# A graph network's edge loop: placing edges in 300 of 500 columns, with a changed count, copy and product

## The chip, the cores and the metric

The kernel runs on one core of one Trainium2 chip. The metric is the device time of one execution in microseconds, lower is better. The core has a matrix engine (TensorE, PE in the profile), a vector engine (VectorE, DVE), a scalar engine (ScalarE, ACT), GpSimd (POOL), which here issues the gathers, and SyncE (SP), which issues the other DMAs.

## The reference

A graph of 3125 nodes with 128 features and 53125 edges: 25000 drawn pairs in both directions, and a loop at each node. The edges are sorted by receiver (dst). Each has a sender (src), one of eight types, and 16 attributes.

```
dst = concat(d, s, loop); order = argsort(dst, stable)      # src in the same order
x = layernorm(x + L0(x))   # 2 layers: sum over edges of W[type] h[src] at dst, then a GRU cell
x = layernorm(x + L1(x))   # 3 layers: mean per relation (type), residual
x = layernorm(x + L2(x))   # degree-normalised: for each sender, sum of x[dst]
x = layernorm(x + L3(x))   # mean of the attributes at receiver and at sender, then an MLP
```

## The kernel before, in words

Nodes are cut into TB = 25 **sender blocks** of BS = 126 (25 x 126 = 3150 >= 3125, so the last block has 101). Edges are cut into tiles of 128 (one edge a lane) and groups of G = 8 tiles, 1024 edges; there are NG = 52 groups, in 13 passes of four.

**The edge loop** (first_loop on each engine) runs once over the groups, in the order of the receivers. GpSimd gathers the message rows of the edges (msg, L495). TensorE sums them by receiver with a one-hot of receivers as the moving operand (L600), sums types and attributes (L605) and sender blocks (L608) the same way, and computes for each edge its **rank**: how many edges of the same sender block came before (L594, L595). VectorE makes the one-hots (L1228, L1276), turns the rank into a slot (L1259 to L1271), and adds the sums into acc (L1282) and nodes (L1286, L1288). A slot is a lane and a column: lane = (rank >> 2) & 127, chunk = rank >> 9, rest = rank & 3, column = 20 x block + 4 x chunk + rest, of 500. A chunk is thus 512 consecutive edges of one sender block. ScalarE turns the column into a tent function, Abs (L980) then Relu (L984), which is a one-hot over 500 columns, and TensorE multiplies it with the lane's one-hot, which carries the edge's payload, into bank 7 of PSUM (place, L580). TensorE places group g - 1 in its turn for group g. At the end bank 7 holds, by slot, sender and receiver code of each edge.

SyncE loads the tile's types and attributes (mark) behind the counts of four groups before. ScalarE stages the gather's indices two groups ahead (stage, L964).

**Layers 1 to 4** don't gather messages by edge any more. They spread the node rows over the slots (spread_slots, L706, copied on L1000 and stored as chunks), gather 149 windows of chunks (rec) and sum them (L731). **The last gathers** (gmsg, 500 tiles of slots, five a turn) sum rows for the third network (L892), and beside them the attributes are summed by sender: VectorE makes ahi (L1640) and their product with the attributes, aprod (L1646), in two instructions of 208 and 192 columns a tile; ScalarE makes the lanes (L1094, L1099); TensorE multiplies them (L899).

**The general path.** flags holds conditions under which slots can't be used: receivers out of order, too many edges in a sender block (CAP), windows that are too full. judge() reduces them to bad_flag. After each of the layers 1 to 4 and after the last gathers, each engine calls general(k), whose body stands under `with bad(eng)`: it is entered only if bad_flag is 1. It computes the layer's sums from the edges themselves:

```
for g in 52 groups:                  # general(k), all engines
    GpSimd: stage indices, gather 8 tiles (and 8 x 128 weights for k = 2, 3, 4)
    for b in 25 blocks of 128 nodes:
        VectorE: lo = key - 128 b; 8 one-hots gen_1h; TensorE: 8 matmuls into bank 0
        VectorE: acc[block b] += bank 0      # then the next b; buffers are single
```

For k = 1 to 4 it first writes the message table of the layer anew (25 blocks, as at the start of the kernel). For k = 4 a further loop over the groups counts the senders.

Of the kernel before, what the change touches and what calls it, by code (L numbers as in the profile page):

```python
# [14 lines left out]
I32 = mybir.dt.int32  # L15
# [36 lines left out]
NTILE = NQ * 4  # L52
CAP = QS * SPAN
# [30 lines left out]
DST_ROWS, SRC_ROWS, SB_ROWS = slice(32, 32 + TC), slice(64, 64 + A), slice(64, 64 + TB)  # L84
# [42 lines left out]
def graph_kernel(nc, xT_d, dst_rows_d, dst_d, src_d, typ_d, mark_d, w_d, b_d, iota_d, out_d):  # L127
    with ExitStack() as ctx:
# [53 lines left out]
        flags = sb("flags", [P, 5])  # L182
# [11 lines left out]
        with ExitStack() as loop_buffers:  # L194
# [3 lines left out]
            big = one("big", [P, 2, 4096])  # L198
# [12 lines left out]
            mark = one("mark", [P, SUB, G * TC])  # L211
            idx_buf = one("idx_buf", [P, SUB, G], I32)
# [11 lines left out]
        with ExitStack() as slot_buffers:  # L224
# [23 lines left out]
            with ExitStack() as gcn_buffers:  # L248
# [10 lines left out]
                ahi = three("ahi", [P, 2, G * TB])  # L259
# [26 lines left out]
        ROWS = 6144  # L286
        ZERO = 4096
# [72 lines left out]

        def feed(k):
            return x if k == 2 else h
# [17 lines left out]
        def _(eng):  # L380
# [4 lines left out]
            eng.dma_start(flat[0:NG, ROWS:ROWS + GE].bitcast(I32), dst_rows_d).then_inc(q("loaded"), 16)  # L385
# [23 lines left out]
            def layer(k):  # L409
                for i in range(NQ):  # L410
# [4 lines left out]
                    eng.dma_start(x1_d[i * P:(i + 1) * P, 0:cols], xs[:, i % XS, 0:cols])\  # L415
# [14 lines left out]
                if k == 1:  # L430
                    eng.wait_ge(q("inv_ready"), 1)
                    eng.dma_start(inv_d, acc[32:32 + T, 0:NU]).then_inc(q("inv_stored"), 16)
# [19 lines left out]
            with eng.Fori(0, PASSES) as it:  # L452
                for s in range(SUB):

                    eng.wait_ge(q("count_mm"), it * SUB + s + 1)
# [37 lines left out]
        def _(eng):  # L493
# [59 lines left out]
            for g in range(NGG):  # L553
                if g >= MSLOTS:
                    eng.wait_ge(q("gcn_sum"), g - MSLOTS + 1)
                for t in range(GT):
                    c = g * GT + t
# [5 lines left out]
        def _(eng):  # L563
# [13 lines left out]
            def first_loop():  # L577
                def place(slot):
# [3 lines left out]
                    last.then_inc(q("placed"), 1)  # L582

                eng.sem_inc(q("count_mm"), SUB)
                eng.sem_inc(q("placed"), 1)
                eng.wait_ge(q("zeros"), 1)
                mm(ps[:, 7, 0:NTILE], wt("ones"), flat[:, ZERO:ZERO + NTILE], start=True, stop=False, skip_group_check=True)
                with eng.Fori(0, PASSES) as it:
                    for s in range(SUB):
                        g = it * SUB + s  # L590
                        own = sb1h[:, s % 2, :].rearrange("p (b t) -> p b t", t=G + 1)
                        ahead = sb_seen[:, s % 2, :].rearrange("p (b t) -> p b t", t=G + 1)
                        eng.wait_ge(q("sb_known"), g + 1)
                        mm(ps[:, 4 + s % 2, 0:TB * G], wt("before"), own[:, :, 1:G + 1], start=True, stop=False)  # L594
                        mm(ps[:, 4 + s % 2, 0:TB * G], wt("ones"), ahead[:, :, 0:G], start=False, stop=True)\  # L595
                            .then_inc(q("rank_mm"), 1)
                        eng.wait_ge(q("onehot"), g + 1)
                        eng.wait_ge(q(f"gathered_{s}"), (it + 1) * (16 * G))
                        for t in range(G):
                            last = mm(ps[:, s % 2, 0:P], msg[:, s, t, :], onehot[:, s % 2, t, :], start=t == 0,  # L600
                                      stop=t == G - 1)
                        last.then_inc(q("summed"), 1)
                        eng.wait_ge(q("marked"), g + 1)
                        for t in range(G):
                            mm(ps[DST_ROWS, 2 + s % 2, 0:P], mark[:, s, t * TC:(t + 1) * TC], onehot[:, s % 2, t, :],  # L605
                               start=t == 0, stop=t == G - 1)
# [1174 lines left out]
```

## Time and profile before

| what | us |
|---|---|
| median of three runs | 3343.04 (3341.57 to 3364.01) |
| the profiled execution's own time | 3341.46 |
| its span, first to last instruction | 3339.6 |
| tables and start, to about | 98 |
| edge loop, about | 98 to 753 |
| first GRU cell | 753 to 815 |
| layers 1 to 4 | 815 to 2555 |
| last gathers | 2583 to 3270 |

Stages overlap a little at their borders. The mean granted TensorE clock is 0.925 of 2.4 GHz. A fp32 matmul is two records of the profile, so eight matmuls are "x16". A row of the timeline merges neighbours of one line; its second number is the time from the first start to the last end. "idle before" names what released the engine; "issue" is time in which it waited for nothing that the profile shows.

### The profile page before, as it was taken

How to read it: one execution, taken by the hardware profiler on the slowest of the kernel's cores; microseconds unless marked ns; L12 is line 12 of the kernel's file. 1: busy time of each engine (PE TensorE's matmuls, PEld its weight loads, DVE VectorE, ACT ScalarE, POOL GpSimd, SP SyncE). 2: the span in 40 equal slices, each digit the busy share in tenths (PEclk: the TensorE clock that was granted, in tenths of full speed). 3: DMA queues.
4: the chain of work that ended last, by engine and by line, in shares of the span. 5: the costliest groups of instructions: out<-in, count | busy, mean ns of one | idle time of the engine just before them, and what ended most of it. 6: DMA issues, size and time to landing. Idle time of an engine off the chain costs nothing.

```text
span 3339.6 us, 49106 instructions
## 1 busy us (share of the span) xinstructions
PE 2850.3 (85%) x16338; PEld 2325.5 (70%) x16338; DVE 2004.5 (60%) x6739; ACT 1062.1 (32%) x1751; POOL 1544.1 (46%) x1641
## 2 busy tenths in 40 slices
PE   6999999997658998779987799877999877777757
PEld 2666666664658985769987799877998545445445
DVE  5655655655377865837754877434775756555524
ACT  2666766763322113430014300242001223222301
POOL 1666665630115640007630166202662777777771
PEclk9999999999878999999999999999998888888867
DMA  7211111112756651778757777577772222222221
GB/s 249 55 49 50 51 48 50 51 29 57 260 175 199 185 152 27 256 243 241 244 179 253 236 240 236 184 251 243 226 244 83 56 56 58 54 57 57 54 52 29
DMA packets 229114, 460.27 MB, mean 138 GB/s; under 512 B 40681, under 2 KB 95337, under 8 KB 228396
## 3 DMA queue, kind: packets, MB, share of 16 engines
q0 software_dynamic: 76992, 217.59, 23.7%
q1 hardware_dynamic: 151924, 240.14, 22.3%
q8 instruction: 112, 1.84, 0.2%
q14 instruction: 86, 0.70, 0.1%
HBM read 309.93 MB, written 147.65 MB: 137 GB/s over the span
## 4 chain that ended last, share of the span: by engine, by line
PE 55%; DMA 16%; POOL 15%; issue 6%; DVE 4%; ACT 3%; SPq 0%; DVEq 0%; POOLq 0%; ACTq 0%
PE ps L731 20%; POOL gmsg L495 15%; DMA chunks<-xs 14%; PE ps L580 11%; PE ps L717 5%; PE ps L600 3%; PE ps L605 3%; ACT xs L1000 2%; PE ps L608 2%; PE ps L706 2%; DMA rec<-chunks,idx 1%; PE ps L765 1%; PE ps L666 1%; PE ps L750 1%; PE ps L685 1%
## 5 line engine op out<-in xcount | busy, mean ns | idle before, releaser
L495 POOL DMA_INDIRECT rec<-chunks,idx x596 | 583.1, 978 | 923.4 <-DMA chunks<-xs 654.1
L731 PE MATMUL ps<-dhot,rec 128*128 128x168 f32 x4768 | 701.5, 309 | 41.6 <-DMA rec<-chunks,idx 30.7
L731 PEld LDWEIGHTS ps<-dhot,rec 128*128 128x128 f32 x4768 | 695.2, 193 | 46.3 <-issue 32.5
L706 PE MATMUL ps<-hrow,shot 126*128 126x128 f32 x4000 | 515.6, 291 | 183.8 <-ACT xs L1000 146.2
L706 PEld LDWEIGHTS ps<-hrow,shot 126*128 126x128 f32 x4000 | 492.9, 204 | 206.2 <-ACT xs L1000 167.5
L495 POOL DMA_INDIRECT gmsg<-gcn_rows,gcn_idx x500 | 532.2, 1064 | 210.9 <-issue 151.8
L1494 DVE TENSOR_SCALAR dhot<-iota,dcode 128x168 f32<-128x168 f32 x2384 | 566.3, 307 | 63.1 <-PE ps L731 57.9
L495 POOL DMA_INDIRECT msg<-messages,idx_buf x416 | 397.0, 954 | 320.7 <-ACT idx_buf L964 202.9
L1479 DVE TENSOR_SCALAR shot<-srow,lane_no 126x512 f32<-126x512 uint8 x500 | 238.0, 486 | 316.6 <-PE ps L706 252.1
L1000 ACT ACTIVATE xs<-ps 128x512 f32<-128x512 f32 x500 | 287.6, 597 | 427.9 <-DMA chunks<-xs 319.0
L580 PE MATMUL ps<-big,lane1h 128*128 128x500 f32 x848 | 369.3, 589 | 0.0
L980 ACT ACTIVATE tmp<-iota,slot_col 128x500 f32<-128x500 f32 x416 | 256.3, 698 | 224.6 <-DVE slot_col L1271 224.6
L892 PE MATMUL ps<-ghot,gmsg 128*128 128x126 f32 x1000 | 172.0, 334 | 181.1 <-DMA gmsg<-gcn_rows,gcn_idx 176.8
L899 PE MATMUL ps<-aprod,alane 128*128 128x400 f32 x832 | 322.7, 546 | 2.7 <-DVE aprod L1646 2.7
L892 PEld LDWEIGHTS ps<-ghot,gmsg 128*128 128x128 f32 x1000 | 158.4, 241 | 210.4 <-issue 190.7
L580 PEld LDWEIGHTS ps<-big,lane1h 128*128 128x128 f32 x848 | 156.8, 190 | 180.1 <-issue 180.1
L899 PEld LDWEIGHTS ps<-aprod,alane 128*128 128x128 f32 x832 | 173.0, 214 | 127.3 <-issue 33.7
L1646 DVE TENSOR_TENSOR aprod<-ahi,amark 128x208 f32<-128x208 f32 x832 | 235.7, 358 | 1.8
L1009 ACT ACTIVATE acc<-ps,bias 128x252 f32<-128x252 f32 (+1 forms) x39 | 18.0, 462 | 677.6 <-PE ps L720 677.6
L1099 ACT ACTIVATE alane<-tmp,w 128x1024 f32<-128x1024 f32 x52 | 59.7, 1148 | 423.6 <-PE ps L899 423.5
L1667 DVE TENSOR_SCALAR ghot<-iota,gcn_lo 128x126 f32<-128x126 f32 x500 | 109.4, 301 | 133.7 <-PE ps L892 133.4
L984 ACT ACTIVATE big<-tmp,w 128x4000 f32<-128x4000 f32 x52 | 188.8, 3631 | 1.7
(239 smaller groups left out, 2810.0 us busy)
## 6 DMA issues: line engine op xcount, KB each, us to landing
chunks<-xs SPq DMA_DIRECT2D x375, 256.0 KB, 4.6
tmp<-inverse_counts SPq DMA_DIRECT2D x36, 1008.0 KB, 9.8
chunks<-xs SPq DMA_DIRECT2D x125, 258.0 KB, 4.3
srow<-lanes_of_slots SPq DMA_DIRECT2D x100, 320.0 KB, 4.3
messages<-big SPq DMA_DIRECT2D x25, 504.0 KB
rec<-chunks,idx POOLq DMA_INDIRECT x596, 3.9
gmsg<-gcn_rows,gcn_idx POOLq DMA_INDIRECT x500
msg<-messages,idx_buf POOLq DMA_INDIRECT x416
```

The costliest lines, as they stand in the source:

```text
L495: eng.indirect_dma_start(buf, None, table, bass.IndirectOffsetOnAxis(ap=index, axis=0)).then_inc(sem, 16)
L580: last = mm(ps[:, 7, 0:NTILE], lane1h[:, slot, t, :], big[:, slot, t * NTILE:(t + 1) * NTILE], start=False, stop=False, skip_group_check=True)
L706: last = mm(ps[:, STAGE1_BANKS[i % 3], j * P:(j + 1) * P], shot[0:BS, i % SS, j * P:(j + 1) * P], hrow[0:BS, sb_, :], start=True, stop=True)
L731: last = mm(ps[:, 4 + i % 2, (v % 3) * WT:(v % 3 + 1) * WT], rec[:, v % RS, j * P:(j + 1) * P], dhot[:, v % DS, j * WT:(j + 1) * WT], star ...
L892: last = mm(in_chunk(ps[:, b // CB, :], b // CB, b), gmsg[:, g % MSLOTS, t, :], ghot[:, g % 3, t, :], start=c % (4 * QS) == 0, stop=c % (4 ...
L899: last = mm(ps[:, 7, 0:TB * A], alane[:, a % 2, t, :], aprod[:, a % 2, t, :], start=a == 0 and t == 0, stop=a == NG - 1 and t == G - 1)
L980: last = act(away[:, t * NTILE:(t + 1) * NTILE], iota[:, 0:NTILE], ACT.Abs, scale=-1.0, bias=slot_col[:, s, t:t + 1])
L984: act(big[:, s % 2, 0:G * NTILE], away, ACT.Relu, scale=-1.0, bias=wt("ones")[:, 0:1])\
L1000: act(xs[:, i % XS, 0:4 * P], ps[:, STAGE1_BANKS[i % 3], :], ACT.Copy).then_inc(q("x1_evac"), 1)
L1479: vec.tensor_scalar(shot[0:BS, i % SS, :], srow[0:BS, s_ % NS, (i % QS) * SPAN:(i % QS + 1) * SPAN], lane_no1[0:BS], None, ALU.is_equal).t ...
L1494: last = vec.tensor_scalar(dhot[:, v % DS, j * WT:(j + 1) * WT], iota[:, 0:WT], dcode[:, v, j:j + 1], None, ALU.is_equal)
L1646: last = vec.tensor_tensor(aprod[:, a % 2, t, b0 * A:b1 * A].rearrange("p (b a) -> p b a", a=A), hi[:, t, b0:b1].unsqueeze(2).to_broadcast ...
```

## The change

- Columns are laid out by chunk first: column = 100 x chunk + 4 x block + rest. A tile is compared with, and placed in, only NEAR = 300 columns from a start that depends on the pass: 0, 100 or 200 (SEGMENTS). A slot outside these columns gets nothing.
- Occupied slots are counted in slots(), and the count, as two small sums (in sixteens and the rest), goes through flags; judge() sets bad_flag if it is below EDGES = 53125. The condition on CAP goes.
- Types, attributes and sender blocks stand in one buffer, marks (56 columns), and are counted by eight matmuls of one set; VectorE writes the sender blocks' one-hot a second time there, ScalarE copies the attributes, and one addition into nodes takes the place of two. SyncE's loads wait for that copy.
- The layers and the last gathers go over slots in the new order (i % TB; gcn_tile), with the stores of chunks at the old addresses.
- aprod is made by one instruction of 400 columns a tile, and ahi lies in PSUM, bank 6.
- big shrinks to 2 x 2400 columns; rows of receivers and zeros lie in lane1h's buffer.

```diff
+QCOLS = 4 * TB
+NEAR = 3 * QCOLS
+SEGMENTS = ((0, 5), (5, 8), (8, PASSES))
...
+        def near_passes():
+            for at, (p0, p1) in enumerate(SEGMENTS):
+                ends_here = at < len(SEGMENTS) - 1
+                yield p0, p1 - ends_here, [at] * SUB
+                if ends_here:
+                    yield p1 - 1, p1, [at] * (SUB - 1) + [at + 1]
+        def gcn_tile(n):
+            r = n % (4 * QS)
+            return r // 4 * QCOLS + n // (4 * QS) * 4 + r % 4
...
-                        last = mm(ps[:, 7, 0:NTILE], lane1h[:, slot, t, :], big[:, slot, t * NTILE:(t + 1) * NTILE],
+                        last = mm(ps[:, 7, at * QCOLS:at * QCOLS + NEAR], lane1h[:, slot, t, :],
+                                  big[:, slot, t * NEAR:(t + 1) * NEAR],
...
-                        for t in range(G):
-                            mm(ps[DST_ROWS, 2 + s % 2, 0:P], mark[:, s, t * TC:(t + 1) * TC], onehot[:, s % 2, t, :],
-                        for t in range(G):
-                            last = mm(ps[SB_ROWS, 2 + s % 2, 0:P], own[:, :, t + 1], onehot[:, s % 2, t, :],
+                            eng.wait_ge(q("attr_kept"), g + 1 + SUB)
+                            for t in range(G):
+                                last = mm(ps[COUNT_ROWS, 2 + s % 2, 0:P], marks[:, s % 2, t, :], onehot[:, s % 2, t, :],
...
+                            eng.wait_ge(q(f"mark_loaded_{s}"), (it + 1) * 16)
+                            eng.wait_ge(q("count_mm"), g + (SUB - 1))
+                            act(marks[:, s % 2, :, MT + T:], by_group(mark[:, s, :], TC)[:, :, T:], ACT.Copy)\
+                                .then_inc(q("attr_kept"), 1)
...
-                            last = act(away[:, t * NTILE:(t + 1) * NTILE], iota[:, 0:NTILE], ACT.Abs, scale=-1.0,
+                                last = act(away[:, t * NEAR:(t + 1) * NEAR], iota[:, ats[s] * QCOLS:ats[s] * QCOLS + NEAR], ACT.Abs, scale=-1.0,
...
-                        st.do(vec.scalar_tensor_tensor(out=rank_f[:, 1, :], in0=rank_i[:, 2, :], scalar=4.0,
+                        st.do(vec.scalar_tensor_tensor(out=rank_f[:, 1, :], in0=rank_i[:, 2, :], scalar=float(QCOLS),
-                        vec.scalar_tensor_tensor(out=slot_col[:, s, :], in0=src_sb[:, tiles], scalar=4.0 * QS,
+                        vec.scalar_tensor_tensor(out=slot_col[:, s, :], in0=src_sb[:, tiles], scalar=4.0,
...
+                st.did(vec.tensor_scalar(none_f, src1_i, 0.0, None, ALU.is_gt))
...
+                st.do(vec.tensor_reduce(ok_f[:], none_f, AX.X, ALU.add))
+                st.do(vec.tensor_copy(placed_i[:, 0:1], ok_f[:]))
+                st.did(vec.tensor_scalar(placed_i[:, 1:2], placed_i[:, 0:1], 4, None, ALU.arith_shift_right))
+                st.did(vec.tensor_scalar(placed_i[:, 2:3], placed_i[:, 0:1], 15, None, ALU.bitwise_and))
+                st.settle()
+                st.did(vec.tensor_copy(flags[:, 4:6], placed_i[:, 1:3]))
...
-                st.do(vec.tensor_reduce(bad_f[:], ps[:, 6, 256:261], AX.X, ALU.max))
+                st.did(vec.tensor_reduce(bad_f[:], ps[:, 6, 256:260], AX.X, ALU.max))
+                st.did(vec.tensor_copy(bad_code[:], ps[:, 6, 261:262]))
+                st.settle()
+                st.do(vec.scalar_tensor_tensor(out=ok_f[:], in0=ps[:, 6, 260:261], scalar=16.0, in1=bad_code[:],
+                                               op0=ALU.mult, op1=ALU.add))
+                st.do(vec.tensor_scalar(bad_code[:], ok_f[:], float(EDGES), None, ALU.is_lt))
+                st.do(vec.tensor_tensor(bad_f[:], bad_f[:], bad_code[:], ALU.max))
...
-                hi = by_group(ahi[:, a % 2, :], TB)
+                hi = by_group(ps[:, 6, P:P + G * TB], TB)
...
-                    for b0, b1 in ((0, 13), (13, TB)):
-                        last = vec.tensor_tensor(
...
+                    last = vec.tensor_tensor(by_group(aprod[:, a % 2, t, :], A), over_tiles(hi[:, t, :], A),
+                                             over_lanes(attrs[:, t, :], TB), ALU.mult)
```

The same loops and waits stand around these lines; ScalarE's loop is written out as five loops over near_passes(), TensorE's as three over SEGMENTS.

## Rows read from the trace of the kernel before

**Rows 1.** The page: span, busy us (share of the span) and instructions of each engine

```profile
span 3339.6 us, 49106 instructions
...
PE 2850.3 (85%) x16338; PEld 2325.5 (70%) x16338; DVE 2004.5 (60%) x6739; ACT 1062.1 (32%) x1751; POOL 1544.1 (46%) x1641
```

**Rows 2.** Stages: start:end, length, busy PE PEld DVE ACT POOL, granted clock, DMA

```profile
15.00:64.00 49.00, 45.08 (x107) 19.35 (x105) 26.08 (x48) 17.52 (x32) 0.00 (x0) 1.00 0.84 300
98.00:753.00 655.00, 655.00 (x3501) 441.41 (x3501) 379.98 (x1635) 449.20 (x517) 374.93 (x393) 1.00 0.18 47
2583.00:3270.00 687.00, 504.55 (x1985) 346.44 (x1984) 373.16 (x1409) 171.91 (x442) 532.24 (x500) 0.83 0.24 55
3212.00:3262.00 50.00, 29.39 (x128) 22.78 (x128) 11.82 (x41) 0.00 (x0) 37.73 (x40) 0.53 0.22 53
```

**Rows 3.** TensorE, one group: start, us, engine, line, operation, out<-in, form, count

```profile
306.06 0.50 PE L594 MATMUL ps<-sb1h,w 128*128 128x200 f32 x2
...
306.74 1.95 PE L600 MATMUL ps<-onehot,msg 128*128 128x128 f32 x16
...
311.83 6.97 PE L580 MATMUL ps<-big,lane1h 128*128 128x500 f32 x16
318.64 0.50 PE L594 MATMUL ps<-sb1h,w 128*128 128x200 f32 x2
```

**Rows 4.** Timeline of VectorE, one group, and a pass's turn

```profile
306.94 0.36 DVE L1259 TENSOR_TENSOR rank_prod<-sb1h,ps 128x200 f32<-128x200 f32 x1 [3.56 <-PE ps L595]
...
308.72 0.17 DVE L1271 SCALAR_TENSOR_TENSOR slot_col<-src_sb,rank_f 128x8 f32<-128x8 f32 x1
308.84 2.14 DVE L1276 TENSOR_SCALAR lane1h<-iota,slot_lane,payload 128x128 f32<-128x128 f32 x8
310.89 0.28 DVE L1282 TENSOR_TENSOR acc<-acc,ps 128x128 f32 x1
...
312.94 0.19 DVE L1245 COPY sb1h<-sb_seen 128x25 f32<-128x25 f32 x1 [0.29 <-issue]
...
314.00 1.66 DVE L1228 TENSOR_SCALAR onehot<-iota,dst_lo 128x128 f32<-128x128 f32 x8
...
690.77 0.19 DVE L1245 COPY sb1h<-sb_seen 128x25 f32<-128x25 f32 x1 [0.73 <-issue]
```

**Rows 5.** Timeline of TensorE, last gathers: a burst at either clock

```profile
2822.58 1.28 PE L892 MATMUL ps<-ghot,gmsg 128*128 128x126 f32 x10
...
3207.24 2.47 PE L892 MATMUL ps<-ghot,gmsg 128*128 128x126 f32 x10 [3.62 <-DMA gmsg<-gcn_rows,gcn_idx]
```

**Rows 6.** Last gathers (count, busy us, mean ns, idle); timeline: loop's 1st and 24th

```profile
L495 POOL DMA_INDIRECT gmsg<-gcn_rows,gcn_idx x500 | 532.2, 1064 | 210.9 <-issue 151.8 <-DMA gcn_rows<-yrows 58.2 <-PE ps L892 0.9
...
69.07 1.08 POOL L495 DMA_INDIRECT msg<-messages,idx_buf  x1 [68.62 <-ACT idx_buf L964]
...
98.11 0.94 POOL L495 DMA_INDIRECT msg<-messages,idx_buf  x1 [0.30 <-issue]
```

**Rows 7.** Groups of instructions in the whole span: Abs and Relu on ScalarE

```profile
L980 ACT ACTIVATE tmp<-iota,slot_col 128x500 f32<-128x500 f32 x416 | 256.3, 698 | 224.6 <-DVE slot_col L1271 224.6
...
L984 ACT ACTIVATE big<-tmp,w 128x4000 f32<-128x4000 f32 x52 | 188.8, 3631 | 1.7
...
L1094 ACT ACTIVATE tmp<-iota,src_lo 128x128 f32<-128x128 f32 x416 | 126.4, 386 | 0.0
...
L1099 ACT ACTIVATE alane<-tmp,w 128x1024 f32<-128x1024 f32 x52 | 59.7, 1148 | 423.6 <-PE ps L899 423.5
```

**Rows 8.** Timeline, last gathers: gathers beside the products, then beside ghot

```profile
2812.95 2.46 POOL L495 DMA_INDIRECT gmsg<-gcn_rows,gcn_idx  x1 [0.30 <-issue]
...
2810.08 4.52 DVE L1646 TENSOR_TENSOR aprod<-ahi,amark 128x208 f32<-128x208 f32 x16
...
3203.45 0.94 POOL L495 DMA_INDIRECT gmsg<-gcn_rows,gcn_idx  x1 [0.30 <-issue]
3203.66 1.07 DVE L1667 TENSOR_SCALAR ghot<-iota,gcn_lo 128x126 f32<-128x126 f32 x5 [5.19 <-PE ps L892]
```

More of the change, by code:

```diff
@@ L211, in graph_kernel @@
             mark = one("mark", [P, SUB, G * TC])
+            marks = one("marks", [P, 2, G, MC])
             idx_buf = one("idx_buf", [P, SUB, G], I32)
@@ L582, in place @@
                     last.then_inc(q("placed"), 1)
+                eng.wait_ge(q("zeros"), 1)
                 eng.sem_inc(q("count_mm"), SUB)
                 eng.sem_inc(q("placed"), 1)
[L586 to L598, printed above, removed]
-                        for t in range(G):
[L600 to L603, printed above, removed]
-                        for t in range(G):
-                            mm(ps[DST_ROWS, 2 + s % 2, 0:P], mark[:, s, t * TC:(t + 1) * TC], onehot[:, s % 2, t, :],
-                               start=t == 0, stop=t == G - 1)
-                        for t in range(G):
-                            last = mm(ps[SB_ROWS, 2 + s % 2, 0:P], own[:, :, t + 1], onehot[:, s % 2, t, :],
-                                      start=t == 0, stop=t == G - 1)
-                        last.then_inc(q("count_mm"), 1)
-                        eng.wait_ge(q("tile_ready"), g + 1)
-                        eng.wait_ge(q("lane_ready"), g + 1)
-                        place((s + 1) % 2)
@@ new lines, in first_loop @@
+                mm(ps[:, 7, 0:NTILE], wt("ones"), lanes_flat[:, GE:GE + NTILE], start=True, stop=False, skip_group_check=True)
+                for at, (p0, p1) in enumerate(SEGMENTS):
+                    with eng.Fori(p0, p1) as it:
+                        for s in range(SUB):
+                            g = it * SUB + s
+                            own = sb1h[:, s % 2, :].rearrange("p (b t) -> p b t", t=G + 1)
+                            ahead = sb_seen[:, s % 2, :].rearrange("p (b t) -> p b t", t=G + 1)
+                            eng.wait_ge(q("sb_known"), g + 1)
+                            mm(ps[:, 4 + s % 2, 0:TB * G], wt("before"), own[:, :, 1:G + 1], start=True, stop=False)
+                            mm(ps[:, 4 + s % 2, 0:TB * G], wt("ones"), ahead[:, :, 0:G], start=False, stop=True)\
+                                .then_inc(q("rank_mm"), 1)
+                            eng.wait_ge(q("onehot"), g + 1)
+                            eng.wait_ge(q(f"gathered_{s}"), (it + 1) * (16 * G))
+                            for t in range(G):
+                                last = mm(ps[:, s % 2, 0:P], msg[:, s, t, :], onehot[:, s % 2, t, :], start=t == 0,
+                                          stop=t == G - 1)
+                            last.then_inc(q("summed"), 1)
+                            eng.wait_ge(q("marked"), g + 1)
+                            eng.wait_ge(q("attr_kept"), g + 1 + SUB)
+                            for t in range(G):
+                                last = mm(ps[COUNT_ROWS, 2 + s % 2, 0:P], marks[:, s % 2, t, :], onehot[:, s % 2, t, :],
+                                          start=t == 0, stop=t == G - 1)
+                            last.then_inc(q("count_mm"), 1)
+                            eng.wait_ge(q("tile_ready"), g + 1)
+                            eng.wait_ge(q("lane_ready"), g + 1)
+                            place((s + 1) % 2, at)
@@ L860, in _ @@
             for b in range(TB):
-                last = mm(ps[0:BS, 3, b:b + 1], block_of(nodes, b)[32:32 + T], wt("ones")[32:32 + T, 0:1], start=True,
+                last = mm(ps[0:BS, 3, b:b + 1], block_of(nodes, b)[TYPE_ROWS], wt("ones")[TYPE_ROWS, 0:1], start=True,
                           stop=True)
@@ L966, in first_loop @@
             def first_loop():
[L967 removed]
+                away = tmp_flat[:, 0:G * NEAR]
                 for s in range(AHEAD):
                     stage(s, s)
+                eng.wait_ge(q("zeros"), 1)
+                eng.sem_inc(q("attr_kept"), SUB)
                 all_stored(eng, 0)
                 eng.sem_inc(q("tile_ready"), 1)
[L972 to L986 removed]
@@ L1463, in invert_counts @@
             def invert_counts():
-                rows_ = acc[32:32 + T, 0:NU]
-                st.do(vec.tensor_scalar(rows_, nodes[32:32 + T, 0:NU], 1.0, None, ALU.max))
+                rows_ = acc[TYPE_ROWS, 0:NU]
+                st.do(vec.tensor_scalar(rows_, nodes[TYPE_ROWS, 0:NU], 1.0, None, ALU.max))
                 vec.reciprocal(rows_, rows_).then_inc(q("inv_ready"), 1)
```

102 lines of the change are left out of this document (50 added, 52 removed).

## The prediction, made before the changed kernel was run

> **What bounds the kernel now.** I read the page first. TensorE is busy 85% of the span, GpSimd 46%, VectorE 60%, ScalarE 32% [rows 1]. Such averages mix stages, so next the same sums by stage [rows 2]: in the edge loop (98 to 753 us) TensorE is busy in every microsecond at the full clock (1.00, which is 2.4 GHz); in the last gather stage (2583 to 3270 us) GpSimd is busy 532 of 687 us and nothing else is near full. Third, one group of the edge loop on TensorE [rows 3]: ranks 306.06, sums 306.74, counts to 311.83, placing until the next group's ranks at 318.64. The period is 12.58 us, and 6.81 of it is placing.
>
> **The part of the change that sets the time.** The new kernel places a tile in 300 of 500 columns, so it must know beforehand in which chunks of a sender block the tile's edges fall. An edge's chunk is its rank among the edges of its sender block, divided by 512, and the chunk is the hundred in its column (100 x chunk + 4 x block + rest). The window starts at column 0 for groups 0 to 18, 100 for groups 19 to 30, and 200 from group 31 on: ScalarE's list changes in the last group of pass 4 and pass 7, and TensorE places a group one turn late, with the same windows. From group 31 on, every edge therefore needs rank 1024 or more.
>
> Blocks hold 126 nodes, but 25 blocks have to cover 3125 nodes, so block 24 has 101. Edges are sorted by receiver, each receiver has 16 drawn edges and its own loop on average (53125 / 3125 = 17). Group 31 begins at edge 31 x 1024 = 31744, receiver 1867; by then a full block has 1867 x 16 x 126 / 3125 = 1204 drawn edges and its own loops, block 24 only 1867 x 16 x 101 / 3125 = 965, and no loops yet. It reaches 1024 in group 33. Counting ranks in the inputs that the reference draws (seed 0), groups 31, 32 and 33 hold 76 edges of block 24 with ranks 948 to 1023: chunk 1, columns 196 to 199, left of the window. No other edge is outside one.
>
> The change provides for this case: slots() now counts the occupied slots and judge() compares the count with 53125. The sum is 53049, so the flag is set, and **all five general passes run on top of the normal path**. In the kernel before the flag is clear: its trace has no instruction of general(). So the forecast is the normal path plus five passes that no row shows; I build these from their parts.
>
> **One general step** (one group of 1024 edges against one block of 128 nodes; 52 x 25 = 1300 a pass). It has single buffers, so it is a chain: loop branch and registers on VectorE, taken as the idle time at the turn of a pass, 0.73 (it is 0.29 inside one) [rows 4]; a small fused operation 0.17 and a wait of 0.06; eight one-hots of 128 columns, 1.66 with one scalar pointer and 2.14 with two [rows 4]; a wait of 0.06; eight matmuls of 128 columns (sixteen records), 1.95 at full clock [rows 3]; then the addition, 0.28 and 0.1 of waits [rows 4]. At full clock that makes 5.01 us, or 5.49 weighted. But TensorE then works 1.95 of 5 us. In the stretch 3212 to 3262, where it runs short bursts between gathers, the clock was granted at 0.53 on the mean, nearly always 1.2 GHz, and the burst of ten records took 2.47 instead of 1.28 us [rows 2, 5]. I take the low level: 1.95 x 2.47 / 1.28 = 3.76, and steps of 6.82 and 7.30 us. Unseen bounds of the step: the gap from 0.29 to 2 us, the clock at either level.
>
> **Per pass.** Before each group's 25 steps GpSimd gathers eight tiles, with nothing beside it (the buffer is freed after the last step): 8 x 1.26 = 10.1 [rows 6], two copies, waits and landing some 3.4, so 13.5 us; in the weighted passes eight gathers of the weights more, 23.5 us. Passes 1 and 5 (unweighted): 1300 x 6.82 + 52 x 13.5 = 9.57 ms each. Passes 2 to 4: 1300 x 7.30 + 52 x 23.5 = 10.71 ms each. To this come four message tables, 49 us each as at the start [rows 2], some 15 us of index arithmetic a pass, and in pass 4 a counting loop of 52 x 6 us: 0.6 ms. Sum 19.1 + 32.1 + 0.6 = 51.8 ms. Clock alone: 1.81 us less a step is 11.8 ms less.
>
> **The normal path under the change,** which runs first in any case.
> - TensorE, a group: 24 matmuls of 128 columns take 311.83 - 306.74 = 5.09, 0.212 each; one of 500 takes 6.81 / 8 = 0.851, so 1.72 ns a column and 0.508 for 300. New: ranks 0.68, 16 x 0.212 (three counts and sums become two sets of eight), 8 x 0.508 = 8.13 us.
> - ScalarE: an Abs of 500 columns takes 256.3 / 416 = 0.616, one of 128 takes 126.4 / 416 = 0.304, so one of 300 0.448 and eight 3.59; Relu 3.63 for 4000 and 1.15 for 1024, so 2.30 for 2400; copies of attributes and indices some 0.5: 6.4 us [rows 7].
> - VectorE: busy 380 us in the loop, 7.3 a group [rows 2]; one addition less (0.28), a comparison of 200 columns more (like rank_prod's product, 0.36 [rows 4]), and some 0.8 of short gaps: 8.2 us.
> - GpSimd: at the start it ran 24 gathers without a wait, 69.07 to 98.11, 1.263 apart [rows 6]. Eight are 10.1 us. So **GpSimd's gathers become the bound** of the loop, not TensorE. What it now waits in a group (12.6 - 10.1 = 2.5 us) goes. Gathers of group 3 can start when ScalarE has finished tile 0, at about 102; 49 groups end at 597, the last lands at 599, and sum, counts and two placings give 610.6 against 753.1: -142 us. Bounds: -228 if GpSimd did not bind, -80 if the loop settles at 11.2 us a group.
> - Counting the slots adds seven small VectorE operations in slots() where all wait: +2 (0 to +3). judge(), the memsets and the new order of the slots (i % 25) lie beside waits for DMA or gathers: 0, at worst +2.
> - The product of attributes: one instruction of 400 columns for two of 208 and 192. VectorE is not the bound there; GpSimd runs its 500 gathers 0.30 apart. But they are not equally long: 0.94 beside the one-hots ghot, up to 2.46 beside the products [rows 8], 0.94 where nothing disturbs [rows 6]. The mean is 1064 ns [rows 6]: 500 x 0.120 = 60 us. The operand ahi moves to PSUM. Beside rank_prod at 306.94, whose product reads PSUM and SBUF [rows 4], the gathers of the loop stay 0.94. I take -55 (-65 to 0).
>
> The Trainium skill (GPSIMD Engine Reference, section 1, Specifications) says that GpSimd shares its SBUF interfaces with VectorE and that they contend when VectorE's instruction has two SBUF inputs or runs in a 2-port mode. By that rule the first cause goes with ahi, as I take it; the one-hots ghot, if they run in a 2-port mode, would go on costing, but the row beside them shows next to nothing [rows 8].
>
> Normal path: the profiled execution took 3341.46 (span 3339.6 [rows 1], 1.6 below the median 3343.04); 3341.46 - 142 + 2 - 55 = 3146 us. **Forecast: 3.15 + 51.8 = 55.0 ms.**
>
> **Rivals.**
> 1. The flag stays clear, and the normal path stands alone: 3146 us, faster by 6%. For it: nothing in the profile; only an error in my reading of rank, window or comparison. Against it: the margin is not small, 965 against 1024 with 76 edges, and one suffices. It decides from rank 1024 in group 31. Chance 0.09.
> 2. The general passes run, but with TensorE at the full clock: 55.0 - 11.8 = 43.2 ms. For it: there is a burst every 5 us without a long pause. Against it: the stretch of [rows 5]. Chance 0.12.
> 3. The passes run and their step is dominated by issue: nested loops, waits against registers, a gap of 2 us or more: 55.0 + 6500 x 1.3 = 63.5 ms. Chance 0.2.
> 4. The flag stays clear and the loop doesn't gain, because the chain through ranks, one-hots and tiles takes the place of TensorE (12 us a group), and the gathers stay long: 3341 - 30 + 2 = 3313 us, within 1%. Chance 0.01.
>
> The forecast itself has 0.58. The range takes in rivals 2 and 3: 40 ms (full clock and the short gap) to 70 ms. Chances: faster by over 1% 0.09, within 1% 0.01, slower by over 1% 0.90; 1% is about what a measurement of this kernel can tell from no change.
>
> **What would show it.** Right: instructions of general() on all engines after each layer; the last gather stage ended by a fifth long stretch; 6500 additions into acc; a clock near 0.5 for nine tenths of the span; in the first 620 us a loop of 10.1 us a group with gathers 0.30 apart and TensorE waiting for them. Wrong: a span of some 3.1 ms and no general instruction. Then the terms -142 and -55 are tested by the loop's period and the mean gather of the last stage.

## The result, and the profile after

The changed kernel takes 51613.5 us (median of ten runs, 51597.7 to 51640.4) against 3345.7 for the kernel before (ten runs, 3340.2 to 3364.0): ratio 15.41, interval 15.38 to 15.44. I forecast 55000 us, range 40000 to 70000, slower with 0.90. The general passes run, as forecast; they are 6% cheaper than forecast. The profiled execution took 51629.1.

The page of the changed kernel: span, busy times, the granted clock in 40 slices, and the shares of the chain that ended last.

```profile
span 51627.3 us, 408214 instructions
...
PE 25822.1 (50%) x120752; PEld 23502.1 (46%) x120752; DVE 17790.6 (34%) x71984; ACT 995.3 (2%) x1903; POOL 4718.1 (9%) x5489
...
PEclk9666666766666666766666667666666676666666
...
PE ps L664 44%; DVE gen_1h L1384 15%; DVE gen_1h L1387 8%; DVE acc L1391 4%; POOL gen_msg L514 3%; DVE gen_lo L1379 2%; DVEq L1374 2%; POOL gen_w L514 2%; PE ps L750 1%; DMA chunks<-xs 1%; POOL gmsg L514 1%; DVEq L1391 1%; DMA gen_w<-invers
```

22805 of TensorE's 25822 busy us, and 71% of the chain, are on L664, L1384, L1387 and L1391, lines of general(), of which the trace of the kernel before has no instruction. The clock of the general stretches stands at 6 or 7 tenths.

Its costliest groups (line, engine, operation, tile, count, busy us, mean ns, idle before). L664 is the burst of eight matmuls, L1384 and L1387 make the weighted and the unweighted one-hots, L1391 is the addition. Every count is that of five full passes: 6500 additions = 5 x 52 x 25, with 104000 matmul records = 6500 x 16; 31200 weighted one-hots = 3900 x 8 and 20800 unweighted = 2600 x 8.

```profile
L664 PE MATMUL ps<-gen_1h,gen_msg 128*128 128x128 f32 x104000 | 22805.3, 408 | 25133.6 <-DVE gen_1h L1384 16713.5 <-DVE gen_1h L1387 6991.1 <-DMA gen_msg<-gcn_rows,gen_stage 717.0
...
L1384 DVE TENSOR_SCALAR gen_1h<-iota,gen_lo,gen_w 128x128 f32<-128x128 f32 x31200 | 8347.5, 342 | 170.0
L1387 DVE TENSOR_SCALAR gen_1h<-iota,gen_lo 128x128 f32<-128x128 f32 x20800 | 4311.1, 281 | 93.6
L1391 DVE TENSOR_TENSOR acc<-acc,ps 128x128 f32 x6500 | 1872.5, 288 | 25204.8 <-PE ps L664 25204.8
```

Stretches (start:end, length, busy PE, PEld, DVE, ACT, POOL, granted clock, DMA share, GB/s): the edge loop, a stretch of pass 1 (unweighted), one of pass 2 (weighted), and the last gather stage, which answers to the third line of [rows 2].

```profile
98.00:615.00 517.00, 454.74 (x2676) 373.89 (x2676) 381.66 (x1631) 319.73 (x565) 380.46 (x393) 1.00 0.23 59
2500.00:3500.00 1000.00, 522.99 (x2368) 482.72 (x2368) 312.32 (x1479) 0.00 (x0) 47.31 (x60) 0.61 0.01 3
14000.00:15000.00 1000.00, 447.24 (x2044) 411.91 (x2045) 331.98 (x1279) 0.00 (x0) 82.03 (x96) 0.64 0.01 3
42110.00:42738.00 628.00, 480.68 (x1997) 329.98 (x1997) 342.70 (x993) 172.04 (x442) 473.36 (x499) 0.87 0.27 61
```

The edge loop holds 455 us of TensorE in 517; in the kernel before it was 655 in 655. The last gather stage is 628 us with 473 of GpSimd; it was 687 with 532. So the edits shorten the normal path that runs underneath.

VectorE and TensorE in general steps (start, us, engine, line): two unweighted steps, the turn to the next group, and one weighted step.

```profile
2501.79 2.80 PE L664 MATMUL ps<-gen_1h,gen_msg 128*128 128x128 f32 x16 [2.80 <-DVE gen_1h L1387]
2504.75 0.29 DVE L1391 TENSOR_TENSOR acc<-acc,ps 128x128 f32 x1 [3.01 <-PE ps L664]
2505.48 0.17 DVE L1379 SCALAR_TENSOR_TENSOR gen_lo<-iota,gen_key 128x8 f32 x1 [0.45 <-DVE acc L1391]
2505.69 1.66 DVE L1387 TENSOR_SCALAR gen_1h<-iota,gen_lo 128x128 f32<-128x128 f32 x8
...
2507.40 3.78 PE L664 MATMUL ps<-gen_1h,gen_msg 128*128 128x128 f32 x16 [2.80 <-DVE gen_1h L1387]
2511.33 0.29 DVE L1391 TENSOR_TENSOR acc<-acc,ps 128x128 f32 x1 [3.99 <-PE ps L664]
```

```profile
2517.91 0.29 DVE L1391 TENSOR_TENSOR acc<-acc,ps 128x128 f32 x1 [3.99 <-PE ps L664]
...
2535.08 0.29 DVE L1391 TENSOR_TENSOR acc<-acc,ps 128x128 f32 x1 [14.14 <-PE ps L664]
```

```profile
14014.15 0.29 DVE L1391 TENSOR_TENSOR acc<-acc,ps 128x128 f32 x1 [3.98 <-PE ps L664]
14014.99 0.17 DVE L1379 SCALAR_TENSOR_TENSOR gen_lo<-iota,gen_key 128x8 f32 x1 [0.55 <-DVE acc L1391]
14015.20 2.14 DVE L1384 TENSOR_SCALAR gen_1h<-iota,gen_lo,gen_w 128x128 f32<-128x128 f32 x8
...
14017.39 3.78 PE L664 MATMUL ps<-gen_1h,gen_msg 128*128 128x128 f32 x16 [3.38 <-DVE gen_1h L1384]
14021.32 0.29 DVE L1391 TENSOR_TENSOR acc<-acc,ps 128x128 f32 x1 [3.98 <-PE ps L664]
```

From one addition to the next (L1391) it is 6.58 us: 0.15 behind the last matmul, 0.29 for the addition, 0.45 of branch and registers, 0.17, 1.66 for the one-hots, 3.78 for eight matmuls, and the rest in small waits. TensorE's idle time before its burst is 2.80 us each time. The burst is 3.78 us in one step and 2.80 in another, where eight matmuls at the full clock took 1.95 [rows 3]. The granted clock of the trace takes only its two levels, 1.2 and 2.4 GHz. It goes from the higher to the lower one at 2502.9, in the middle of the 2.80 us burst, and stays there through the bursts after it. Between the 25th addition of a group and the first of the next lie 17.17 us. The weighted step is 7.17 us with the burst at the low level.

### The profile page after: what moved, and what is told of

Read it like the earlier page. It is cut to its first block, busy times and chain, and to the rows that moved or that the text cites. A ratio compares the mean times of both kernels' runs of the same rounds, so it can differ in the third digit from the quotient of the medians.

```text
span 51627.3 us, 408214 instructions
## 1 busy us (share of the span) xinstructions
PE 25822.1 (50%) x120752; PEld 23502.1 (46%) x120752; DVE 17790.6 (34%) x71984; ACT 995.3 (2%) x1903; POOL 4718.1 (9%) x5489
## 4 chain that ended last, share of the span: by engine, by line
PE 48%; DVE 29%; issue 11%; POOL 7%; DVEq 4%; DMA 2%; ACT 0%; POOLq 0%; SPq 0%; ACTq 0%
PE ps L664 44%; DVE gen_1h L1384 15%; DVE gen_1h L1387 8%; DVE acc L1391 4%; POOL gen_msg L514 3%; DVE gen_lo L1379 2%; DVEq L1374 2%; POOL gen_w L514 2%; PE ps L750 1%; DMA chunks<-xs 1%; POOL gmsg L514 1%; DVEq L1391 1%; DMA gen_w<-inverse_counts,gen_stage 1%; DVEq L1379 1%; POOL msg L514 1%
## 5 line engine op out<-in xcount | busy, mean ns | idle before, releaser
L664 PE MATMUL ps<-gen_1h,gen_msg 128*128 128x128 f32 x104000 | 22805.3, 408 | 25133.6 <-DVE gen_1h L1384 16713.5
L664 PEld LDWEIGHTS ps<-gen_1h,gen_msg 128*128 128x128 f32 x104000 | 20996.4, 308 | 26944.7 <-DVE gen_1h L1384 17810.9
L1391 DVE TENSOR_TENSOR acc<-acc,ps 128x128 f32 x6500 | 1872.5, 288 | 25204.8 <-PE ps L664 25204.8
L1384 DVE TENSOR_SCALAR gen_1h<-iota,gen_lo,gen_w 128x128 f32<-128x128 f32 x31200 | 8347.5, 342 | 170.0
L1387 DVE TENSOR_SCALAR gen_1h<-iota,gen_lo 128x128 f32<-128x128 f32 x20800 | 4311.1, 281 | 93.6
L1379 DVE SCALAR_TENSOR_TENSOR gen_lo<-iota,gen_key 128x8 f32 x6500 | 1086.2, 167 | 6840.6 <-DMA gen_w<-inverse_counts,gen_stage 3592.3
L514 POOL DMA_INDIRECT gen_msg<-messages,gen_stage x1664 | 1574.5, 946 | 656.3 <-issue 492.8
L514 POOL DMA_INDIRECT gen_w<-inverse_counts,gen_stage x1248 | 1177.4, 943 | 380.4 <-issue 380.4
L514 POOL DMA_INDIRECT gen_msg<-gcn_rows,gen_stage x416 | 393.8, 947 | 160.8 <-issue 120.0
```

Of the source, the lines that this page charges most:

```text
L514: eng.indirect_dma_start(buf, None, table, bass.IndirectOffsetOnAxis(ap=index, axis=0)).then_inc(sem, 16)
L664: last = mm(ps[:, 0, 0:P], gen_msg[:, t, :], gen_1h[:, t, :], start=t == 0, stop=t == G - 1)
L1379: gst.do(vec.scalar_tensor_tensor(out=gen_lo[:], in0=iota[:, ds(b, 1)].to_broadcast([P, G]), scalar=-float(P), in1=gen_key[:, tiles], op0= ...
L1384: last = vec.tensor_scalar(gen_1h[:, t, :], iota[:, 0:P], gen_lo[:, t:t + 1], gen_w[:, t:t + 1], ALU.is_equal, ALU.mult)
L1387: last = vec.tensor_scalar(gen_1h[:, t, :], iota[:, 0:P], gen_lo[:, t:t + 1], None, ALU.is_equal)
L1391: gst.do(vec.tensor_tensor(acc[:, block_b], acc[:, block_b], ps[:, 0, 0:P], ALU.add))
```

## The experiments

**1. What sets the flag?** My account was: 76 edges of block 24 in groups 31 to 33, left of the third window. Three kernels test it: the window moved, and judge()'s bound on either side of the number.

```diff
-SEGMENTS = ((0, 5), (5, 8), (8, PASSES))
+SEGMENTS = ((0, 5), (5, 9), (9, PASSES))      # e1, and e6
...
-... float(EDGES), None, ALU.is_lt))           # judge()
+... float(EDGES - 76), None, ALU.is_lt))      # e2; e3 has EDGES - 75
```

> The changed kernel with one number altered: the third window (columns 200 to 499) begins at pass 9 (group 35) and not at pass 8 (group 31). Theory: the general passes run only because 76 edges of block 24 in groups 31 to 33 fall left of the window; by group 35 every block is past rank 1024, so the count is 53125, the flag stays clear and the normal path stands alone: 3146 us by the terms of the prediction; with the loop end (615.1) and the gather stage (627 us) that the changed kernel's trace shows, 3341.5 - 138 + 3 - 57 = 3150 us, ratio 0.942. Rival: the count itself is wrong (two small sums, sixteens and rest, or the zeroing of the slots), then the flag stays set and the time stays at 51.6 ms.

> The changed kernel with its windows as they are, and only the bound in judge() lowered from 53125 to 53049; the 76 edges outside the windows are left out of layers 1 to 4 and of the last gathers. Theory: the sum of occupied slots is exactly 53049, the flag stays clear: 3150 us, and no instruction of the general path. Rival, a count lost elsewhere: 51.6 ms.

> As the kernel before it, with the bound one higher, 53050. Theory: 53049 is below it, the flag is set, 51.6 ms. If fewer than 76 edges were lost, this one stays at 3.15 ms. With the bound of 53049 the pair fixes the number of lost edges at 76.

Measured: e1 3191.1 us, ratio 0.9495 (0.9439 to 0.955), the kernel before beside it 3361.8; e2 3183.8 and e3 51646.8, one execution each. The page's first lines of e1 and e2, with no instruction of general() in either:

```profile
span 3189.7 us, 47207 instructions
...
PE 2651.0 (83%) x15506; PEld 2256.5 (71%) x15506; DVE 1980.5 (62%) x6333; ACT 935.5 (29%) x1803; POOL 1496.1 (47%) x1641
```

```profile
span 3182.0 us, 47207 instructions
```

With a bound of 53049 the flag is clear, with 53050 it is set: the sum of occupied slots is 53049, so exactly 76 edges have no slot, and no other condition sets the flag. Moving the third window by four groups brings them all back (e1 keeps the full bound of 53125). The windows are shown to be the cause, and the count by two small sums is exact here. (e2 leaves the 76 edges out of its output; it serves to find the number and is no remedy.) The start of the third window, one pass too early, costs 48.4 ms.

**2. Is the loss the general passes alone?** The kernel before, its flag set by hand in judge():

```diff
-                st.do(vec.tensor_scalar(bad_f[:], bad_f[:], 1.0, None, ALU.min))
+                st.do(vec.tensor_scalar(bad_f[:], bad_f[:], 1.0, None, ALU.max))
```

> The kernel before, with its flag set by hand (min with 1 made a max). Theory: the general passes are the whole loss and have the same price on top of either kernel: the changed kernel took 51629 with a normal path of about 3150, so they cost 48.48 ms, and this one takes 3341 + 48479 = 51.82 ms (51.7 to 51.95). The sum that I predicted for them would give 3341 + 51800 = 55.1 ms. Rival, that the changed kernel's general path is slower for its own reasons (buffers moved): this one below 51.5 ms.

Measured 51827.8 us, one execution, where 51.82 ms was expected. With the kernels of the same chip, the passes cost 51827.8 - 3361.8 = 48466 us on top of the kernel before, and 51646.8 - 3191.1 = 48456 us on top of the changed one (e3 less e1). The new layout of buffers and columns makes them neither slower nor faster by more than these runs can tell.

**3. The clock's term.** I had all bursts at the low level, 3.76 us; the trace shows both levels. To learn what sets the level, TensorE is kept busy while VectorE works:

```diff
                             last.then_inc(q("gen_mm"), 1)
+                            for t in range(G):
+                                mm(ps[:, 7, 0:P], wt("ones"), wt("ident"), start=True, stop=True)
```

> The changed kernel with its general passes, and in each general step eight more matmuls of 128 columns on constants, into an unused bank, behind the eight real ones; the output does not depend on them. They lie beside VectorE's addition and one-hots (2.8 us a step, 3.3 weighted). Theory A: TensorE's bursts are slow because it idles in every step; kept busy, the granted clock rises from 0.65 to nearly 1, a burst of eight takes 1.95 us and a step about 4.9 (5.4 weighted) and not 6.32 (6.87): 6500 x 1.4 = 9 ms less, about 42.5 ms. Theory B: the clock stays where it is, the added matmuls take 2.8 to 3.8 us and stick out behind VectorE's work: steps of 7.0 to 7.5, 55 to 57 ms.

Measured 42618.5 us in one execution: 9.0 ms less, by adding 52000 matmuls. A stretch of pass 1 and one of pass 2 (the granted clock stands before the DMA share), and one step with its filler on TensorE:

```profile
2500.00:3500.00 1000.00, 728.09 (x5926) 693.08 (x5925) 391.35 (x1850) 0.00 (x0) 63.11 (x80) 0.95 0.02 4
14000.00:15000.00 1000.00, 618.08 (x5039) 588.17 (x5039) 407.52 (x1571) 0.00 (x0) 92.58 (x108) 0.92 0.01 3
```

```profile
2500.58 1.95 PE L667 MATMUL ps<-w 128*128 128x128 f32 x16
2500.89 0.29 DVE L1393 TENSOR_TENSOR acc<-acc,ps 128x128 f32 x1 [2.26 <-PE ps L664]
...
2503.55 2.05 PE L664 MATMUL ps<-gen_1h,gen_msg 128*128 128x128 f32 x16 [1.02 <-DVE gen_1h L1389]
...
2505.75 0.29 DVE L1393 TENSOR_TENSOR acc<-acc,ps 128x128 f32 x1 [2.26 <-PE ps L664]
```

The step is 2505.75 - 2500.89 = 4.86 us; the burst of eight real matmuls takes 2.05 us and not 3.78 or 2.80; the clock is granted at 0.95 and 0.92 where it was 0.61 and 0.64. So TensorE's idle time in each step is what held the clock down: with part of it filled (1.02 us before a burst are left of 2.80), the clock is nearly full. This also prices rival 2 of the prediction (43.2 ms, full clock): it came out at 42.6.

**4. The loop's new bound.** The prediction said GpSimd's gathers, not TensorE. Windows of 400 columns put some 1.38 us a group back on TensorE (5.64 - 4.31 = 1.33 measured):

```diff
-NEAR = 3 * QCOLS
-SEGMENTS = ((0, 5), (5, 8), (8, PASSES))
+NEAR = 4 * QCOLS
+SEGMENTS = ((0, 7), (7, PASSES))
```

> The changed kernel with windows of 400 columns (starts 0 and 100, the second from pass 7), which hold every edge. Placing costs 8 x 100 columns more a group: 8 x 100 x 1.72 ns = 1.38 us on TensorE (8.13 to 9.5 us), and some 1.6 us on ScalarE (to 8.0). Theory: GpSimd's gathers at 9.9 to 10.1 us a group are the loop's bound, so the loop ends at the same time, within 5 us (about 620), and the time is its partner's within 10 us. Rival: TensorE is still the bound, then the loop is 52 x 1.38 = 72 us longer, and so is the time.

It ran on one chip with a control and with e1's kernel again (e6), and with a variant on the order of the slots (e7; the loads of lanes, the codes and the degrees follow the same index):

```diff
-                    at = (i % TB * QS + i // TB) * P
+                    at = i * P                                 # SyncE, layer()
...
-                    sb_ = i % TB
-                    if i < TB and sb_ % CB == 0:
+                    sb_ = i // QS                              # TensorE, spread_slots()
+                    if i % QS == 0 and sb_ % CB == 0:
```

> The kernel before, unchanged, for a profile on the same chip as the three kernels after it. The moved window gave 3191 beside a before of 3362 (171 less) where 191 less was expected; its profile lies longer than that of the kernel before by 5.3, 6.4 and 6.1 us in the spreading of layers 2, 3 and 4 (first to last spreading matmul: 164.5, 166.4 and 164.6 before; 169.8, 172.8 and 170.7 there), which was costed at nothing. Theory A, the new order of the slots: here 164 to 167 again. Theory B, that chip: here 170 or more.

> The kernel with the third window moved to pass 9, again, as the partner of the two that follow. Theory A: spreading of layers 2 to 4 at 170 to 173 us while the kernel before has 164 to 167, and a ratio of 0.949. Theory B (the chip): both alike, and a ratio nearer to 0.943.

> The moved window, and the layers go over the slots block by block again, as in the kernel before: consecutive stores lie side by side in DRAM, and the rows are read block by block. The windows and the columns stay. Theory A (the new order costs 5 to 6 us in each of layers 2 to 4): the spreading is back at 164 to 167 us, and the time is 16 to 20 us under its partner's. Theory B: no difference, within 5 us.

Measured: control 3347.1; e6 3166.7, ratio 0.9455 (0.9425 to 0.9485); e7 3168.5, ratio 0.9466 (0.9437 to 0.9496); e8 3158.6, ratio 0.9438 (0.9407 to 0.9469). TensorE in one group, first e6 (300 columns), then e8 (400):

```profile
301.28 4.31 PE L599 MATMUL ps<-big,lane1h 128*128 128x300 f32 x16
305.43 0.50 PE L615 MATMUL ps<-sb1h,w 128*128 128x200 f32 x2
...
307.92 2.02 PE L621 MATMUL ps<-onehot,msg 128*128 128x128 f32 x16 [1.65 <-DMA msg<-messages,idx_buf]
...
311.75 4.31 PE L599 MATMUL ps<-big,lane1h 128*128 128x300 f32 x16
```

```profile
305.11 5.64 PE L599 MATMUL ps<-big,lane1h 128*128 128x400 f32 x16
...
311.27 1.95 PE L621 MATMUL ps<-onehot,msg 128*128 128x128 f32 x16
...
315.03 5.64 PE L599 MATMUL ps<-big,lane1h 128*128 128x400 f32 x16
```

With 300 columns TensorE waits 1.65 us (1.12 in the next group) for the gathered rows; with 400 the wait is gone, filled by the longer placing, and the period is 9.92 us (305.11 to 315.03). The first GRU matmul starts at 618.5 in e6 and at 621.3 in e8: 2.8 us later, not 72. So TensorE isn't the bound. That GpSimd is, its own waits show, first in e6 and then in the control (engine, what it waited for: us in total, times, longest us; 110 to 600 us):

```profile
POOL msg L514 <- issue: 116.1, 381, 0.3
POOL msg L514 <- ACT idx_buf L982: 1.2, 4, 0.3
...
POOL msg L495 <- ACT idx_buf L964: 104.2, 39, 2.9
POOL msg L495 <- issue: 87.9, 273, 1.9
```

From the 25th gather on, none in e6 comes more than 0.3 us behind the one before it, and none in e8; in the control GpSimd waits up to 2.9 us. From the 25th gather to the last, eight take 10.22 us in e6 and 10.20 in e8. TensorE's 9.92 us with 400 columns is just under that: in e8 it runs without a wait until it has worked off the lead that the gathers had at the start (from about the 33rd group the period is up to 10.6). Hardly any more could be put on it for nothing. The hundred columns cost nothing that this measurement can tell, and every edge of these inputs, counted one by one, lies in the windows of 400 wherever from pass 5 to pass 8 the second one begins.

For e7, the layers in the old order of slots: no difference (3168.5 against 3166.7). The spreading of layers 2 to 4 (first to last spreading matmul) is 164.3, 167.4 and 164.1 us in e6, 164.9, 167.4 and 168.2 in e7, and 164.8, 164.0 and 166.4 in the control. The same kernel had 169.8, 172.8 and 170.7 in e1, on another chip, where the kernel before was slower too (3361.8). So the 5 to 6 us a layer belong to that chip or that execution and not to the kernel; there is no profile of the kernel before from that chip to tell the two apart. Theory A fell.

**5. The product of attributes.** The edit joins two things: one instruction for two, and ahi in PSUM for SBUF. On the moved window, each alone and neither:

```diff
-                hi = by_group(ps[:, 6, P:P + G * TB], TB)
+                hi = by_group(ahi[:, a % 2, :], TB)             # e9, e10
-                    last = vec.tensor_tensor(by_group(aprod[:, a % 2, t, :], A), ...
+                    for b0, b1 in ((0, 13), (13, TB)):          # e9, e11
+                        last = vec.tensor_tensor( ...
```

> The moved window with the product of attributes as in the kernel before: two instructions of 208 and 192 columns, ahi in SBUF. Theory: the gathers beside the products are long again, the mean gather is 1064 ns and not 949, and 500 of them, which bound the last gather stage, make it 55 to 58 us longer (about 672 us from the first to the last matmul of the gathered rows, against 614): ratio 0.9455 + 57/3349 = 0.9625. Rival: the shorter stage came from the new order of the slots in gcn_tile(); then the stage stays at 614.

> The moved window, one instruction of 400 columns a tile, but ahi in SBUF. Theory A (what lengthens a gather is that both operands of VectorE's product lie in SBUF): mean gather 1040 to 1070 ns, stage 665 to 675 us. Theory B (the number of products counts, or the gaps between them): 949 ns, stage 614.

> The moved window, two instructions of 208 and 192 columns a tile, but ahi in PSUM. Theory A (two SBUF operands): mean gather 949 ns, stage 614 us. Theory B (number of products): 1064 ns, stage 672.

e10 and e11 were executed once each, e9 and e6 six times.

| kernel | instructions a tile | ahi in | mean gather ns | gather stage us | time us |
|---|---|---|---|---|---|
| e9 | 2 | SBUF | 1083 | 679.8 | 3257.1 |
| e10 | 1 | SBUF | 1012 | 644.5 | 3217.7 |
| e11 | 2 | PSUM | 954 | 617.0 | 3185.9 |
| e6 (another chip) | 1 | PSUM | 948 | 613.8 | 3166.7 |

(The stage is from the first to the last matmul on gathered rows. e9's ratio is 0.9653, 0.9619 to 0.9687.) Gathers beside the products in e9, in e10, and in e11:

```profile
2728.43 4.53 DVE L1683 TENSOR_TENSOR aprod<-ahi,amark 128x208 f32<-128x208 f32 x16
...
2730.20 3.58 POOL L515 DMA_INDIRECT gmsg<-gcn_rows,gcn_idx  x1 [0.30 <-issue]
```

```profile
2719.82 3.97 DVE L1682 TENSOR_TENSOR aprod<-ahi,amark 128x400 f32<-128x400 f32 x8
...
2721.52 1.15 POOL L515 DMA_INDIRECT gmsg<-gcn_rows,gcn_idx  x1 [0.30 <-issue]
```

```profile
2705.36 4.46 DVE L1682 TENSOR_TENSOR aprod<-ps,amark 128x208 f32<-128x208 f32 x16
2706.17 0.95 POOL L514 DMA_INDIRECT gmsg<-gcn_rows,gcn_idx  x1 [0.30 <-issue]
```

With ahi in PSUM the gathers are 0.95 us beside sixteen products as beside eight: the place of the operand is the cause, and with it the number of instructions is worth some 3 us of stage (617.0 against 613.8, on two chips). With ahi in SBUF the number matters as well: a gather beside short products with hardly a gap lasted 3.58 us, until 0.8 us after the products' end; beside products of 400 columns it took 1.15 (the next one too). These are single gathers, and others beside short products took 0.95. Over the whole stage, the gathers in whose first 0.94 us a product runs take 1302 ns on the mean in e9 (190 of them), 1120 in e10 (182) and 952 in e11 (219); the others take 949 to 955. Neither theory alone was right for e10: 1012 lies between. Of the 66 us from e9 to the last row, the operand alone gives 63 (679.8 to 617.0), the single instruction alone 35 (679.8 to 644.5).

## Why the prediction was right, and where its sizes were off

**The flag.** Right, step by step: the block of 101 nodes, its 76 edges with rank under 1024 in groups 31 to 33, the sum of 53049, and judge(). e2 and e3 fix the number, e1 the place. The receiver at which group 31 begins is 1871 and not 1867, and block 24 has 948 edges there and not 965; these were averages, and the count from the inputs, which the forecast rests on, is exact. Rivals 1 and 4 (flag clear) are out.

**Normal path plus five passes.** Right in kind: e4 gives the passes the same price on the other kernel. The sizes follow, with the first and the last addition of the five passes:

```profile
1184.94 0.29 DVE L1391 TENSOR_TENSOR acc<-acc,ps 128x128 f32 x1 [20.88 <-PE ps L664]
```

```profile
9951.48 0.29 DVE L1391 TENSOR_TENSOR acc<-acc,ps 128x128 f32 x1 [3.60 <-PE ps L664]
```

```profile
51546.93 0.29 DVE L1391 TENSOR_TENSOR acc<-acc,ps 128x128 f32 x1 [3.99 <-PE ps L664]
```

Pass 1 is 9951.5 - 1184.9 = 8767 us from addition to addition; pass 5 is 8774, passes 2 to 4 10080, 10075 and 10085. I had 9.57 and 10.71 ms. Together 47.78 ms against 51.2. What is left of 51.63, less a normal path of some 3.15, is 0.70 ms for tables, index arithmetic and the counting loop, where I had 0.6. The difference of 3.4 ms comes from three terms of the sum, each too large:
- **The clock.** "I take the low level", 3.76 us in every step. A step lasts 6.32 us on the mean (6.87 weighted; 24 intervals in each of 260 groups), less TensorE's idle time of 2.80 (3.38 weighted, to be read at the burst of 14017.39): 3.52 and 3.49 us. The low burst itself was right (3.78), but the granted clock is at its full level for 23% of pass 1 and 27% of pass 2. 2600 x 0.24 + 3900 x 0.27 = 1.7 ms.
- **The gap.** I took the turn of a pass, 0.73 [rows 4]; it is 0.45 and 0.55. Small waits give back 0.02 a step: 2600 x 0.26 + 3900 x 0.16 = 1.3 ms.
- **The turn of a group.** From the last addition of a group to the first of the next it is 17.3 us on the mean, 11.0 over a step, where I had 13.5; weighted it is 29.5 us, 22.6 over a step, where I had 23.5: 104 x 2.5 + 156 x 0.9 = 0.4 ms. I had charged the gathers in full beside a whole step; a part of their time passes beside the next step's one-hots, which don't need them.

"A clock near 0.5 for nine tenths of the span" was thus wrong as a sign: it is 0.61 to 0.64. The stretch that I took it from [rows 2, 5] has a pause of 3.62 us ahead of its burst, the general step one of 2.80; e12 shows that it is TensorE's idle time that holds the clock down. Rival 3 (issue-dominated steps) is out by the gap of 0.45.

**The loop, -142 us.** The first GRU matmul starts at 615.1 in the changed kernel and at 618.5 in e6, against 753.1 before: -138 and -135. The bound was right. What was off is the pace of the gathers: 10.22 us for eight in e6 (10.18 in the changed kernel) and not 10.1, which over 49 groups is 4 to 6 us; the last 1 to 3 lie behind the last gather. "The gathers of the loop stay 0.94" beside VectorE doesn't hold under the change: the mean over 416 gathers is 972 ns in e6, 956 in the control. About one in a group is long:

```profile
302.34 0.94 POOL L514 DMA_INDIRECT msg<-messages,idx_buf  x1 [0.30 <-issue]
...
304.90 1.28 POOL L514 DMA_INDIRECT msg<-messages,idx_buf  x1 [0.30 <-issue]
...
335.37 1.48 POOL L514 DMA_INDIRECT msg<-messages,idx_buf  x1 [0.30 <-issue]
```

```profile
302.37 0.37 DVE L1269 TENSOR_TENSOR sb1h<-iota,src_sb 128x200 f32<-128x200 f32 x1
...
335.54 0.36 DVE L1275 TENSOR_TENSOR marks<-iota,src_sb 128x200 f32<-128x200 f32 x1
335.82 0.22 DVE L1277 TENSOR_TENSOR marks<-typ_f,iota 128x64 f32<-128x64 f32 x1
```

The long ones stand beside the comparison of 200 columns that the change adds to marks (L1275); its inputs and its output lie in SBUF. Over e6's loop from its 25th gather on, the 50 gathers that run beside it take 1114 ns on the mean, the other 342 take 952. In 43 of the 50, L1275 follows the end of the one-hots (L1251) within the gather's first 0.94 us: they take 1137 ns; 6 where it doesn't take 965. And the like comparison into sb1h (L1269), with the same two inputs, leaves the gather beside it at 0.94 (944 ns over 41 of them). So it is the added comparison in this place, right behind the one-hots, and not any comparison with two inputs in SBUF. This is read from the rows, not tried alone; which part of that run of instructions holds the gather stays open. The Trainium skill (GPSIMD Engine Reference, section 1, Specifications), which I had quoted for the products, says that two SBUF inputs contend; I held it against the products and not against the instruction that the change itself adds. The trace agrees with it for the products, and for the loop only in part: L1275 agrees, L1269 doesn't.

**The last gathers, -55 us.** Measured -57.7 (671.5 in the control, 613.8 in e6), and 500 x (1064 - 948) ns = 58. The cause that I named, ahi's place, is shown by e11 against e9; the rule just cited puts e11 on the one side and e9 and e10 on the other, and so they fell (954 against 1083 and 1012 ns); how much it costs, that section doesn't say.

**slots(), +2, and the rest, 0.** From the first GRU matmul to the first spreading matmul it is 66.3 us in e6 and 64.9 in the control: +1.4. e6's span is 179.0 under the control's; loop and last gathers give -192.3, the layers between them +8.5 and the stretch behind the last gather +4.8. e8 has no surplus in the layers (-7.0), and the one of e6 I take as scatter between executions. The one at the end is not: from the last matmul on gathered rows to the end it is 65.6 us in both profiles of the kernel before, and 70.3 to 72.8 in all seven of kernels with windows of 300 columns and a clear flag (e1, e2, e6, e7, e9 to e11). The granted clock is at its low level for 29 to 35 us of it there, and for 18 in the kernel before; in e8 it is 67.3 us with 20. So it is TensorE's clock in this last stretch, some 5 us that I had at nothing; what lowers it there was not tried. Normal path: 3146 forecast from a before of 3341.5, ratio 0.9415; measured 0.9455, its interval from 0.9425: slightly too good a forecast, by the pace of the loop and this last stretch.

## What to carry to other kernels

A fast path with a guard is a step function of the data: before pricing what the fast path gains, count in the inputs whether the guard holds, above all at the last, shorter block; here one unit in a table of windows was worth over 14 times the kernel's time (48.4 ms on 3.35). If the bound has moved away from the engine that the narrowing relieved, take the wider window back: 400 columns cost nothing against 300 and hold every edge, though they leave TensorE only 0.3 us a group under the gathers. Where GpSimd issues gathers without a pause, put one operand of VectorE's products beside it into PSUM, and read the mean of one gather by what stands beside it.

## What the runs showed of the hardware that I had not expected

- TensorE's clock, in a chain that repeats every 6.3 us with 2.8 us of idle time, goes between its two levels: bursts of the same eight matmuls took 2.80 and 3.78 us in neighbouring steps, and the granted clock was 0.61 on the mean. Eight matmuls a step, put into the idle time, brought it to 0.95 and took 9.0 of 51.6 ms off, although they compute nothing.
- How much a gather is lengthened by VectorE depends on how VectorE's time is cut up: the gathers beside products of 0.28 us in a row took 1302 ns on the mean and up to 3.58 us, beside products of 0.5 us 1120 ns and up to 1.36 us, with the same data in the same places.
- Two operands in SBUF don't lengthen every gather: beside L1269 it stayed 944 ns, beside the like L1275 right behind the one-hots it took 1137.
- Chips differ by more than the terms argued over here: the unchanged kernel had medians of 3361.8, 3348.7 and 3369.5 us on three chips. Differences of 20 us between chips say nothing of the kernel; the control's profile from e6's own chip put right what e1 alone had suggested wrongly.
